# Graph network on one core: the front of the attention layers in one stage, relu at the reads

## The chip, the cores and the metric

One Trainium2 chip, one core. The metric is the device time of one execution in microseconds (us), as the median of several. Engines: PE is TensorE's matmuls and PEld its weight loads, DVE is VectorE, ACT is ScalarE, POOL is GpSimd; SP (SyncE) only issues DMAs here. [...]

## The reference, cut to what matters

A graph of 3125 nodes (padded to 25 blocks of 128 rows) with 256 features and 50000 edges passes through four sublayers, each on a layer norm with relu of the running `x`. The last two hold four attention layers: three in the third sublayer (g0, g1, g2) and one in the fourth (g3, with a self loop for each node and a bias).

```python
feat = (h @ W).reshape(N, H, D)                      # 4 heads of 64
el = jnp.sum(feat * al[None], axis=-1)
er = jnp.sum(feat * ar[None], axis=-1)
e = jax.nn.leaky_relu(el[src] + er[dst], 0.2)
a = softmax of e over the edges of one dst
out = jax.ops.segment_sum(a[:, :, None] * feat[src], dst)
if residual: out = out + h                           # g0 and g1
h = jax.nn.relu(out)                                 # g0 to g2
```

## The kernel before, in words

The edges were turned once into a dense 3200 x 3200 table of counts in DRAM. `gat_layer` (L1604) runs one attention layer, as four stages one after the other; a stage is an `nc.Block()` with a program for each engine, and all engines meet at its end before the next begins.

1. `project` (L226, tag g?p). SP loads the weights and two attention vectors; DVE multiplies and reduces them to 8 more weight columns (L333, L338). Then for each of 25 blocks: PE turns two 128x128 parts of `h` (L290), ACT copies them from PSUM (L316), PE multiplies them with the 264 columns (L305; each f32 product is two matmuls with a weight load each), DVE copies 256 features (L347) and 8 terms (L349) from PSUM. For g3 POOL adds the bias to `x` meanwhile (L272).
2. `attention_terms` (L1252, g?t). From the terms er and el: extremes over the nodes (POOL's all-reduce, L1284), four exponentials on ACT, er turned by PE (L1288), copied (L1319) and written to DRAM (L1278).
3. `weighted_features` (L1338, g?w). Ten items (5 groups of 5 blocks, 2 sides): DVE multiplies features by exponentials (L1361) and sets a column (L1363), ACT rounds to bf16 (L1390), DVE takes the rest (L1370), ACT rounds it (L1393), DVE takes the last part (L1374). The result is `parts`.
4. `attend` (L1398, g?a). SP loads the er rows (L1429) and the table's columns (L1425). 28 items (7 chunks of target blocks, 4 heads), each of 7 units: ACT makes a mask by sigmoid (L1489), DVE splits it in two (L1568, L1574), PE multiplies both with `parts` (L1462, L1464), 5000 matmuls in all, ACT takes the sums from PSUM (L1480), DVE scales and adds (L1515 to L1552). Four mask slots and two PSUM halves tie the engines together. On ACT and DVE all is unrolled; on PE the four wide chunks are the passes of one hardware loop (L1467) with four items in its body, the three narrow chunks those of a second (L1470). At the end one instruction takes the relu of all of `h` (L1601, g0 and g1) or adds it to `x` (L1599, g2).

`step` and `link`: `link` makes DVE wait for its own last instruction.

Of the kernel before, what the change touches and what calls it, by code (L numbers as in the profile page):

```python
# [15 lines left out]
P = 128  # L16
# [14 lines left out]
H = 4  # L31
D = 64
# [193 lines left out]
def project(nc, tag, h, kk, weights, width, out, ident, stacked=None, loaded=None, attention=None, shared=None,  # L226
# [8 lines left out]
    full = width + (2 * H if attention or shared is not None else 0)  # L235
    with ExitStack() as ctx:
# [16 lines left out]
        def _(sync):  # L253
# [8 lines left out]
            if attention:  # L262
                for k in range(2):
                    sync.dma_start(vectors[:, k, :], attention[k].rearrange("h (o d) -> o (h d)", o=1).to_broadcast([P, width])).then_inc(w_in, 16)
# [14 lines left out]
        def _(pe):  # L279
# [5 lines left out]
            for n in range(NB + 2):  # L285
# [6 lines left out]
                if n == 1:  # L292
                    if stacked:
                        pe.wait_ge(w_ready, 3)
                    elif attention:
                        pe.wait_ge(w_ready, 2)
                    elif loaded is None:
                        pe.wait_ge(w_in, 16)
                if n >= 2:
                    b = n - 2  # L300
                    pe.wait_ge(turn_copied, b + 1)
                    if b >= UN:
                        pe.wait_ge(taken, (b - UN + 1) * (2 if attention else 1))
# [15 lines left out]
        def _(dve):  # L319
# [10 lines left out]
            if attention:  # L330
                dve.wait_ge(w_in, 48)
                for k in range(2):
                    dve.tensor_tensor(products[:, k], w[:, :, 0:width], vectors[:, k:k + 1, :].to_broadcast([P, kk, width]),  # L333
                                      ALU.mult).then_inc(w_multiplied, 1)
# [5 lines left out]
            for n in range(NB):  # L340
                dve.wait_ge(made, n + 1)
                own = width if attention else full
                if added:
                    dve.wait_ge(bias_added, n // BG + 1)
                    dve.tensor_tensor(out[:, n, 0:own], out[:, n, 0:own], ps_o[:, n % UN, 0:own], ALU.add).then_inc(taken, 1)
                else:
                    dve.tensor_copy(out[:, n, 0:own], ps_o[:, n % UN, 0:own]).then_inc(taken, 1)  # L347
                if attention:
                    dve.tensor_copy(attention[2][:, :, n, :], ps_o[:, n % UN, width:full].rearrange("p (k h) -> p k h", k=2)).then_inc(taken, 1)  # L349
            dve.wait_ge(taken, NB * (2 if attention else 1))  # L350
# [901 lines left out]
def attention_terms(nc, tag, ident, t, er_rows):  # L1252
# [4 lines left out]

    with ExitStack() as ctx:
        s = Scope(nc, ctx, tag)
        ext = s.sb("ext", [P, 12], F32)  # L1260
# [7 lines left out]
        ps = s.ps("ps", [P, 512])  # L1268
        step_s, ext_ready, ext_done, er_turned, er_copied, er_out, exps = (s.sem(n) for n in (
# [417 lines left out]
```

## Time and profile before

| what | us |
|---|---|
| median of 3 runs | 4582.62 (4581.59 to 4592.7) |
| the profiled execution's own time | 4589.54 |
| its span | 4587.8 |
| PE, PEld busy | 2683.6, 2338.9 |
| DVE, ACT, POOL busy | 3300.8, 2458.8, 1498.3 |
| mean granted clock | 0.78 |

The four attention layers fill the span from 2146.9 us to about 4573 us. A row of the stage table gives a stretch in us from the span's start, its length, each engine's busy time with its instructions, the granted clock and the DMA share. A row of the timeline gives a start, a time that covers all of its instructions (x4: four of them), the engine, the line, output and inputs, and in brackets how long the engine had been idle and what ended that.

### The profile page before, as it was taken

To read this page: it belongs to the slowest core of one execution; us is meant where nothing else is said; L and a number is where in the kernel's file an instruction comes from. 1 tells how busy PE (TensorE), PEld (TensorE's weight loads), DVE (VectorE), ACT (ScalarE), POOL (GpSimd) and SP (SyncE) were. 2 spreads that over 40 slices of the span, in tenths; PEclk is the share of its full clock that TensorE was granted. 3 is DMA by queue.
4 is the path that set the end of the run, shared out by engine and by line. 5 is a ranking of instruction groups with operands and counts; after the bars stand their busy time and mean duration, and the time that the engine had idled before them with its cause. 6 is when DMAs were issued, how large, how long until landed. Compare 5 with 4: busy or idle time off the path is not lost. (4 is left out here: it accounts for less than half of the span.)

```text
span 4587.8 us, 75546 instructions
## 1 busy us (share of the span) xinstructions
PE 2683.6 (58%) x26874; PEld 2338.9 (51%) x26874; DVE 3300.8 (72%) x5736; ACT 2458.8 (54%) x4684; POOL 1498.3 (33%) x1226
## 2 busy tenths in 40 slices
PE   2223222058600566564399974889847888639997
PEld 2112111034400334333399874878837888538887
DVE  4999666043300677776799987889977889779997
ACT  3223222000200544442699975878948889669997
POOL 0777788866667777770000000000000000100000
PEclk8555555579855666666799997999978999879999
DMA  6223232266100222220121211121102121012111
GB/s 265 33 33 49 33 33 9 0 159 163 45 17 18 51 50 50 49 46 5 39 71 43 57 33 37 44 71 36 55 5 75 42 64 56 10 39 66 47 56 58
DMA packets 330204, 242.67 MB, mean 53 GB/s; under 512 B 86728, under 2 KB 318410, under 8 KB 328906
## 3 DMA queue, kind: packets, MB, share of 16 engines
q1 hardware_dynamic: 246474, 188.80, 14.0%
q0 software_dynamic: 82304, 29.95, 6.8%
q10 hardware_dynamic: 1152, 20.58, 1.1%
q8 instruction: 133, 2.18, 0.2%
q14 instruction: 141, 1.16, 0.1%
HBM read 211.56 MB, written 27.68 MB: 52 GB/s over the span
## 5 line engine op out<-in xcount | busy, mean ns | idle before, releaser
L484 POOL DMA_INDIRECT table<-adj_value,adj_cell x392 | 620.8, 1584 | 198.7 <-issue 190.0
L1462 PE MATMUL g1a_ps<-g_parts,g1a_pos 128*128 128x195 bf16 x2500 | 440.0, 251 | 123.5 <-DVE g1a_side L1574 115.7
L1462 PE MATMUL g2a_ps<-g_parts,g2a_pos 128*128 128x195 bf16 x2500 | 436.8, 250 | 120.9 <-DVE g2a_side L1574 99.8
L985 POOL DMA_INDIRECT l_row<-node_rows,l_rec x416 | 460.4, 1107 | 132.8 <-issue 126.1
L1462 PE MATMUL g3a_ps<-g_parts,g3a_pos 128*128 128x195 bf16 x2500 | 431.4, 248 | 107.5 <-DVE g3a_side L1574 106.5
L1462 PE MATMUL g0a_ps<-g_parts,g0a_pos 128*128 128x195 bf16 x2500 | 430.4, 248 | 105.8 <-DVE g0a_side L1574 104.9
L704 DVE TENSOR_SCALAR_CACHE_REDUCE adj_same<-adj_rows,adj_key 128x1792 bf16<-128x1792 f32 (+1 forms) x392 | 448.7, 1209 | 30.3 <-issue 13.7
L999 PE MATMUL l_ps<-l_value,l_hot 128*128 128x260 f32 x832 | 345.4, 577 | 181.8 <-issue 92.9
L1489 ACT ACTIVATE g1a_side<-g1a_er,g_elb 128x512 f16<-128x512 f32 (+1 forms) x700 | 407.8, 663 | 76.0 <-PE g1a_ps L1464 71.8
L539 PE MATMUL adj_ps<-adj_pair,adj_same 128*128 128x2 bf16 x2940 | 133.7, 165 | 532.8 <-DVE adj_same L704 530.1
L1489 ACT ACTIVATE g2a_side<-g2a_er,g_elb 128x512 f16<-128x512 f32 (+1 forms) x700 | 407.8, 664 | 69.9 <-PE g2a_ps L1464 65.7
L1464 PE MATMUL g1a_ps<-g_parts,g1a_side 128*128 128x195 bf16 x2500 | 440.0, 251 | 0.0
L1464 PE MATMUL g2a_ps<-g_parts,g2a_side 128*128 128x195 bf16 x2500 | 436.7, 250 | 0.0
L130 POOL DMA_INDIRECT records<-rec,place x392 | 384.4, 981 | 157.3 <-issue 115.3
L1489 ACT ACTIVATE g3a_side<-g3a_er,g_elb 128x512 f16<-128x512 f32 (+1 forms) x700 | 407.9, 664 | 46.4 <-PE g3a_ps L1464 42.0
L1489 ACT ACTIVATE g0a_side<-g0a_er,g_elb 128x512 f16<-128x512 f32 (+1 forms) x700 | 407.9, 664 | 44.0 <-PE g0a_ps L1464 39.5
L1464 PE MATMUL g3a_ps<-g_parts,g3a_side 128*128 128x195 bf16 x2500 | 431.4, 248 | 0.0
L1464 PE MATMUL g0a_ps<-g_parts,g0a_side 128*128 128x195 bf16 x2500 | 430.4, 248 | 0.0
L539 PEld LDWEIGHTS adj_ps<-adj_pair,adj_same 128*128 128x128 bf16 x2940 | 111.7, 105 | 555.4 <-issue 551.6
L1042 ACT ACTIVATE l_tmp<-l_row,l_rec 128x64 f32<-128x64 f32 x416 | 102.1, 333 | 517.6 <-DMA l_row<-node_rows,l_rec 517.6
L999 PEld LDWEIGHTS l_ps<-l_value,l_hot 128*128 128x128 f32 x832 | 219.6, 283 | 278.4 <-issue 184.2
L1462 PEld LDWEIGHTS g1a_ps<-g_parts,g1a_pos 128*128 128x128 f16 x2500 | 246.8, 99 | 141.6 <-issue 138.3
(380 smaller groups left out, 6413.4 us busy)
## 6 DMA issues: line engine op xcount, KB each, us to landing
gcn_cols<-table SPq DMA_DIRECT2D x24, 1600.0 KB, 8.2
adj_rows<-key_rows SPq DMA_DIRECT2D x28, 896.0 KB, 4.4
table<-zeros ACTq DMA_DIRECT2D x8, 2512.5 KB, 27.3
g0a_cols<-table SPq DMA_DIRECT2D x8, 1024.0 KB, 5.5
g1a_cols<-table SPq DMA_DIRECT2D x8, 1024.0 KB, 5.4
g2a_cols<-table SPq DMA_DIRECT2D x8, 1024.0 KB, 6.1
g3a_cols<-table SPq DMA_DIRECT2D x8, 1024.0 KB, 5.4
l_row<-node_rows,l_rec POOLq DMA_INDIRECT x416, 2.6
```

What stands on the lines that cost most here:

```text
L130: pool.indirect_dma_start(out=records.dram, out_offset=bass.IndirectOffsetOnAxis(records.place[:, t:t + 1], 0), in_=records.rec[:, t, :], ...
L484: pool.indirect_dma_start(out=table.rearrange("(w o) -> w o", o=1), out_offset=bass.IndirectOffsetOnAxis(cell[:, u, k:k + 1], 0), in_=valu ...
L539: last = pe.matmul(ps[:, u, 2 * k:2 * k + 2], same[:, r * GT + k, :], equal, start=(j == 0 and k == 0), stop=False, skip_group_check=True)
L704: dve.tensor_scalar(same[:, r * GT + j:(r + 1) * GT, :].rearrange("p k q -> p (k q)"), rows[:, u, j * P:GT * P], key[:, bass.ds(n * GT + j ...
L985: pool.indirect_dma_start(out=row[:, u, k, :], out_offset=None, in_=node_rows, in_offset=bass.IndirectOffsetOnAxis(rec[:, j, 0:1].bitcast( ...
L999: pe.matmul(ps[:, j % BANKS, 0:MW], hot[:, g % 2, k, :], value[:, g % 2, k, :], start=True, stop=True).then_inc(summed, 1)
L1042: last = act.activation(tmp[:, v, k, :], row[:, u, k, D:2 * D], ACT.Copy, scale=rec[:, j, 3:4])
L1462: pe.matmul(bank[:, 0:HW], pos[:, slot, b - b0, j * P:(j + 1) * P], parts[:, b, 0, k, :], start=(b == 0), stop=False, skip_group_check=True)
L1464: last = pe.matmul(bank[:, HW:2 * HW], side[:, slot, b - b0, j * P:(j + 1) * P], parts[:, b, 1, k, :], start=False, stop=(b == NB - 1), sk ...
L1489: last = act.activation(side[:, slot, b - b0, 0:width], er[:, n % 2, 0:width], ACT.Sigmoid, bias=t["elb"][:, b, k:k + 1], scale=STEEP)
```

## The change

The four stages become two. A new `gat_terms` holds `project`, `attention_terms` and `weighted_features`; `attend` stays. Within it:

- PE turns all of `h` first, two blocks at a time, and makes the 8 term columns of all 25 blocks (8-column products) four pairs behind; only then come the 256-column features, from the turned blocks that are kept. After the first five blocks PE turns er.
- ACT takes the turned blocks from PSUM with relu, in pairs. DVE copies all terms at once, and multiplies the features straight from PSUM, so that the 25 feature copies and 25 term copies are gone. `whole` has three slots, and the rest is taken in place.
- SP loads the first chunk's table columns and the first er rows in this stage, and ACT ends it with one sigmoid. The bias of g3 is added to `x` by DVE.
- The relu of `h` over all features is gone: the next layer takes it where it reads `h` (the turned copy, and the residual add as a scalar_tensor_tensor with max). In g2 each item adds its part to `x`.

```diff
@@ in gat_terms, SP
+            sync.dma_start(w[:, :, 0:256], ...)            # and the two vectors, the bias
+            for g in range(len(GROUPS)):
+                columns.load_cols(sync, g, 0)
             sync.wait_ge(er_copied, 1)
             sync.dma_start(er_rows, er_t[0:NB * H, :]).then_inc(er_out, 16)
             sync.wait_ge(er_out, 16)
+            columns.load_er(sync, 0)
+            columns.load_er(sync, 1)
@@ PE (BEHIND = 4, PAIRS of blocks)
+            for m in range(len(PAIRS) + BEHIND):
+                if m < len(PAIRS):
+                    if m >= 3:
+                        pe.wait_ge(turn_copied, m - 2)
+                    for b in PAIRS[m]:
+                        for k in range(2):
+                            at = m % 3 * 512 + b % 2 * 256 + k * P
+                            last = pe.transpose(ps_o[:, 1, at:at + P], h[:, b, k * P:(k + 1) * P], ident[:])
+                    last.then_inc(turn_ready, 1)
+                if m >= BEHIND:
+                    if m == BEHIND:
+                        pe.wait_ge(w_ready, 2)
+                    pe.wait_ge(turn_copied, m - BEHIND + 1)
+                    for b in PAIRS[m - BEHIND]:
+                        for k in range(2):
+                            last = pe.matmul(ps_e[:, b * 2 * H:(b + 1) * 2 * H], turned[:, b, k * P:(k + 1) * P], w[:, k, 256:full],
+                                             start=(k == 0), stop=(k == 1))
+            last.then_inc(terms_made, 1)
+            for b in range(NB):
+                if b >= 10 and b % 5 == 0:
+                    pe.wait_ge(scaled, 2 * (b // 5 - 1))
+                for k in range(2):
+                    last = pe.matmul(ps_o[:, b // 5 % 2, ...], turned[:, b, ...], w[:, k, 0:256], start=(k == 0), stop=(k == 1))
+                if b % 5 == 4:
+                    last.then_inc(features_made, 1)
+                if b == 4:
+                    pe.wait_ge(terms_copied, 1)
+                    pe.transpose(ps_e[0:NB * H, 256:256 + P], er..., ident[:]).then_inc(er_turned, 1)
@@ ACT, before the exponentials, and at the end
+            for m, pair in enumerate(PAIRS):
+                act.wait_ge(turn_ready, m + 1)
+                act.activation(turned[:, pair[0]:pair[-1] + 1, :]..., ps_o[:, 1, ...], ACT.Relu).then_inc(turn_copied, 1)
...
+            act.activation(first_sign[:], elb[:, 0, 0:1], ACT.Sigmoid).then_inc(sign_loaded, 1)
@@ DVE
+            if x is not None:
+                for g in range(NG): dve.tensor_tensor(rows, rows, bias_all[:].to_broadcast([P, BG, 256]), ALU.add)
+            dve.wait_ge(terms_made, 1)
+            dve.tensor_copy(t["er_el"][:], ps_e[:, 0:NB * 2 * H]...).then_inc(terms_copied, 1)
...
             def column(n):
+                dve.wait_ge(features_made, g + 1)
+                dve.wait_ge(exps, side + 1)
+                if n >= 3:
+                    dve.wait_ge(lo_done, n - 2)
+                dve.tensor_tensor(whole[:, n % 3, ...], ps_o[:, g % 2, 0:5 * 256]..., spread(weight...), ALU.mult)
@@ attend, add and the end
-                    step.add(dve.tensor_tensor(h[:, rows, at], total[:, 0:nblk, 0:D], h[:, rows, at], ALU.add))
+                    step.add(dve.scalar_tensor_tensor(h[:, rows, at], h[:, rows, at], 0.0, total[:, 0:nblk, 0:D], ALU.max, ALU.add))
+                else:
+                    step.add(dve.scalar_tensor_tensor(last_x[:, rows, at], total[:, 0:nblk, 0:D], 0.0, last_x[:, rows, at], ALU.max, ALU.add))
...
-                if last_x is not None:
-                    dve.scalar_tensor_tensor(last_x[:], h[:], 0.0, last_x[:], ALU.max, ALU.add).then_inc(finished, 1)
-                else:
-                    dve.tensor_scalar(h[:], h[:], 0.0, None, ALU.max).then_inc(finished, 1)
```

## Rows read from the trace of the kernel before

**Rows 1.** Stage table: first stage to attend's first matmul, g0 to g3; GB/s last.
```profile
2146.90:2252.30 105.40, 31.49 (x151) 25.51 (x151) 64.99 (x111) 46.38 (x64) 0.39 (x1) 0.63 0.13 38
2736.90:2837.60 100.70, 31.90 (x152) 25.89 (x153) 65.00 (x111) 46.43 (x64) 0.36 (x1) 0.64 0.13 39
3354.70:3453.00 98.30, 30.57 (x151) 24.98 (x152) 65.00 (x111) 46.41 (x64) 0.36 (x1) 0.66 0.13 41
3985.70:4090.20 104.50, 30.40 (x151) 24.76 (x151) 65.85 (x116) 46.43 (x64) 14.72 (x6) 0.65 0.13 39
```

**Rows 2.** Stage table, g1's front in four: products, terms, weighted features, attend's start.
```profile
2744.40:2775.90 31.50, 30.50 (x146) 24.99 (x146) 12.43 (x50) 8.56 (x23) 0.00 (x0) 0.90 0.00 1
2775.90:2780.40 4.50, 0.29 (x1) 0.13 (x1) 2.89 (x14) 2.40 (x5) 0.36 (x1) 0.71 0.05 13
2780.40:2825.00 44.60, 0.00 (x0) 0.00 (x0) 43.61 (x40) 25.88 (x20) 0.00 (x0) 0.50 0.00 0
2825.00:2837.60 12.60, 0.02 (x1) 0.05 (x2) 3.59 (x3) 8.85 (x14) 0.00 (x0) 0.50 0.88 266
```

**Rows 3.** Stage table, attend from its first to its last matmul, g0 to g3.
```profile
2252.30:2728.30 476.00, 436.27 (x5000) 419.72 (x5000) 441.95 (x605) 430.38 (x716) 0.00 (x0) 1.00 0.17 50
2837.60:3346.00 508.40, 446.24 (x5000) 427.17 (x5000) 442.47 (x605) 430.57 (x715) 0.00 (x0) 0.96 0.16 48
3453.00:3955.50 502.50, 442.55 (x5000) 425.01 (x5000) 433.86 (x578) 430.61 (x716) 0.00 (x0) 0.97 0.17 49
4090.20:4568.60 478.40, 437.46 (x5000) 420.36 (x5000) 444.94 (x626) 430.32 (x715) 0.00 (x0) 0.99 0.17 50
```

**Rows 4.** Timeline of PE at g1's first return to the wide loop's top.
```profile
2919.91 0.32 PE L1462 MATMUL g1a_ps<-g_parts,g1a_pos 128*128 128x195 bf16 x1 [5.83 <-DVE g1a_side L1574]
```

**Rows 5.** DMA view, instruction queues (packets, MB), g1's wide passes 2 to 4, 2913.9:3167.3.
```profile
q8 instruction: 27, 0.44, 0.8%
```

**Rows 6.** The same for g0's wide passes 2 to 4, 2331:2549.5; no other instruction queue.
```profile
q14 instruction: 6, 0.05, 0.1%
```

**Rows 7.** Stage table, a stretch inside g1's second wide pass.
```profile
2934.50:2993.30 58.80, 54.59 (x637) 53.37 (x635) 55.30 (x70) 53.06 (x82) 0.00 (x0) 1.00 0.17 51
```

**Rows 8.** DMA view, instruction queue of PE in the same stretch.
```profile
q8 instruction: 5, 0.08, 0.6%
```

**Rows 9.** Timeline of PE in g1's `project`: f32 matmuls at clock 0.5 and at 1.0.
```profile
2737.00 1.08 PE L290 MATMUL g1p_ps_t<-ident,h 128*128 128x128 f32 x4 [8.74 <-PEq L1398]
2744.88 1.97 PE L305 MATMUL g1p_ps_o<-g1p_w,g1p_turned 128*128 128x264 f32 x4
...
2752.97 0.38 PE L290 MATMUL g1p_ps_t<-ident,h 128*128 128x128 f32 x2
2753.18 1.06 PE L305 MATMUL g1p_ps_o<-g1p_w,g1p_turned 128*128 128x264 f32 x4
```

**Rows 10.** Timeline of PE, the smallest matmuls with a load each, clock 0.5.
```profile
1499.13 0.59 PE L1007 MATMUL l_ps_m<-l_diag,l_ones 4*128 4x4 f32 x2 [1.02 <-DVE l_diag L1125]
600.07 0.35 PE L539 MATMUL adj_ps<-adj_pair,adj_same 128*128 128x2 bf16 x8 [0.82 <-DVE adj_same L704]
```

**Rows 11.** Timeline, two starts of the same step in g1's weighted features.
```profile
2789.39 1.48 DVE L1361 TENSOR_TENSOR g1w_whole<-g_feat,g_u 128x1280 f32<-128x1280 f32 x1
2793.72 1.48 DVE L1361 TENSOR_TENSOR g1w_whole<-g_feat,g_u 128x1280 f32<-128x1280 f32 x1
```

**Rows 12.** Timeline: g0's terms, DVE after the all-reduce.
```profile
2192.05 0.16 DVE L1322 TENSOR_TENSOR g0t_mid<-g0t_ext_all 128x4 f32<-128x4 f32 x1 [5.10 <-POOL g0t_ext_all L1284]
```

**Rows 13.** Timeline: g1's first sigmoids of attend.
```profile
2830.03 9.91 ACT L1489 ACTIVATE g1a_side<-g1a_er,g_elb 128x512 f16<-128x512 f32 x16 [3.46 <-DMA g1a_er<-er_rows]
```

**Rows 14.** Groups by line: DVE with one operand in PSUM (busy us, mean ns).
```profile
L1161 DVE TENSOR_TENSOR l_acc<-l_acc,l_ps 128x260 f32 x416 | 176.6, 425 | 59.9 <-PE l_ps L999 16.9 <-DVE l_acc L1161 1.7 <-issue 0.7
```

**Rows 15.** Timeline: the relu at the ends of g0 and g2.
```profile
2732.97 3.49 DVE L1601 TENSOR_SCALAR h<-h 128x6400 f32<-128x6400 f32 x1
...
3960.27 6.83 DVE L1599 SCALAR_TENSOR_TENSOR x<-h,x 128x6400 f32<-128x6400 f32 x1 [0.46 <-DVE h L1544]
```

More of the change, by code:

```diff
@@ L223, with project @@
 UN = 4
-def project(nc, tag, h, kk, weights, width, out, ident, stacked=None, loaded=None, attention=None, shared=None,
+def project(nc, tag, h, kk, weights, width, out, ident, stacked=None, loaded=None, shared=None,
             added=False, biased=None, records=None):
-    full = width + (2 * H if attention or shared is not None else 0)
+    full = width + (2 * H if shared is not None else 0)
     with ExitStack() as ctx:
@@ L341, in _ @@
                 dve.wait_ge(made, n + 1)
[L342 removed]
                 if added:
                     dve.wait_ge(bias_added, n // BG + 1)
[L345 removed]
+                    dve.tensor_tensor(out[:, n, 0:full], out[:, n, 0:full], ps_o[:, n % UN, 0:full], ALU.add).then_inc(taken, 1)
                 else:
[L347 to L350, printed above, removed]
+                    dve.tensor_copy(out[:, n, 0:full], ps_o[:, n % UN, 0:full]).then_inc(taken, 1)
+            dve.wait_ge(taken, NB)
 def zero_table(nc, zeros, table, table_zero):
@@ L1249, with gat_terms @@
 assert set(WIDTHS[:WIDE]) == {WIDTHS[0]} and set(WIDTHS[WIDE:]) == {WIDTHS[WIDE]}
-def attention_terms(nc, tag, ident, t, er_rows):
+def gat_terms(nc, tag, h, weights, att_src, att_dst, t, parts, er_rows, columns, ident, x=None, bias=None):
+    full = 256 + 2 * H
     with ExitStack() as ctx:
         s = Scope(nc, ctx, tag)
+        turned = s.sb("turned", [P, NB, 256], F32)
+        w = s.sb("w", [P, 2, full], F32)
+        whole = s.sb("whole", [P, 3, 5, H, DW], F32)
+        spare = whole[:].rearrange("p a b h d -> p (a b h d)")
+        vectors = spare[:, 0:512].rearrange("p (v n) -> p v n", v=2)
+        products = spare[:, 512:1536].rearrange("p (v k n) -> p v k n", v=2, k=2)
+        bias_all = s.sb("bias_all", [P, 1, 256], F32) if x is not None else None
         ext = s.sb("ext", [P, 12], F32)
@@ L1540, in divide @@
                 rows, at, k, nblk = places(n)
-                plain = loops is None and not residual
                 dve.wait_ge(step.sem, step.n)
-                to = h[:, rows, at] if plain else total[:, 0:nblk, 0:D]
-                step.add(dve.tensor_tensor(to, total[:, 0:nblk, 0:D], spread(rden[:, 0:nblk], nblk, D), ALU.mult))
+                step.add(dve.tensor_tensor(total[:, 0:nblk, 0:D], total[:, 0:nblk, 0:D], spread(rden[:, 0:nblk], nblk, D), ALU.mult))
             def add(n):
@@ L1613, in gat_layer @@
         parts = s.sb("parts", [P, NB, 2, H, HW], BF16)
-        with ExitStack() as inner:
-            feat = h if x is not None else inner.enter_context(nc.sbuf_tensor(tag + "_feat", [P, NB, 256], F32))
-            project(nc, tag + "p", h, 2, weights, 256, feat, ident, attention=(att_dst, att_src, t["er_el"]),
-                    biased=(x, bias) if x is not None else None)
-            attention_terms(nc, tag + "t", ident, t, er_rows)
-            weighted_features(nc, tag + "w", feat, t, parts)
-        attend(nc, tag + "a", table, t, parts, er_rows, h, ident, residual, x, last_x)
+        columns = Columns(s, table, er_rows)
+        gat_terms(nc, tag + "t", h, weights, att_src, att_dst, t, parts, er_rows, columns, ident, x, bias)
+        attend(nc, tag + "a", columns, t, parts, h, ident, residual, x, last_x)
 def program(nc, a, out):
```

162 lines of the change are left out of this document (83 added, 79 removed).

## The prediction

> **What bounds the kernel now.** I read the stage table first, since the mean of the span mixes unlike parts. The change touches the four attention layers only. From the start of a layer's first stage to the first matmul of `attend` pass 105.4, 100.7, 98.3 and 104.5 us [rows 1], 408.9 together. PE is busy for about 31 us in each, DVE for 65, ACT for 46: it is a chain of stages, in which one engine after the other sets the pace. In g1 [rows 2] the products take 31.5 us (PE busy for 30.5), the terms 4.5, the weighted features 44.6 (DVE busy for 43.6), the start of `attend` 12.6 with hardly any work on PE. Ahead of these stand 7.5 us for the weights and their extra columns.
>
> Then comes `attend`: 476.0, 508.4, 502.5 and 478.4 us [rows 3] for nearly the same busy times. g0 and g1 run the same code on equal shapes, so their 32.4 us have another cause. In g1 PE stood still for 5.83 us as it came back to the loop's top, though the mask that it is said to wait for was made in time [rows 4]. The DMA view has the cause: in the wide passes 2 to 4 of g1 PE's instruction queue fetched 27 packets of 16 KB [rows 5], in those of g0 none (q8 is missing there) [rows 6]. So PE keeps a loop body in a local memory if it can; in g0 it can, in g1 it can't, and then each return to the top fetches anew and stands, and the granted clock falls (0.96 over the loops, against 1.00) [rows 3].
>
> **Where the loops will lie.** This decides 32 us per layer, so it comes before the change's own terms. A body of the wide loop has 4 items of 400 loads and matmuls and 16 others, and 2 at the end: 1666 instructions. A packet holds about 256: five packets came while 1272 loads and matmuls ran [rows 7, 8], with about 50 others 264 each. So the body is 6.5 packets long: it touches 7 of them if its top lies at most 126 instructions behind a border, else 8. From one layer's top to the next PE's stream has 1666 + 1269 (narrow loop) + 300 (`project`) + 2 + 21 double waits + some 12 for stages and loop set-up, about 3270, which is 12 packets and 198. If 7 packets stay resident and 8 don't, g0's top must lie at 0 to 44 for the pattern fits, doesn't, doesn't, fits [rows 3] to come out: 0 to 44, then 198 more, 140 more, 82 more, each modulo 256. All four agree, which is why I trust it.
>
> [...]
>
> The change adds to PE per layer 100 loads and 100 matmuls for the separate terms, one wait, and takes 21 waits and 4 stage instructions: +176. g0's top goes to 176 to 220 (doesn't fit), and with a stride of 118 the others go to 38 to 82 (fits), 156 to 200 (doesn't), 18 to 64 (fits). So two layers stall again, g0 and g2 instead of g1 and g2. Net: g0 +32.4, g1 -32.4, nothing over the kernel. My count would have to be wrong by more than 18 for the first of these to change.
>
> **The change, part by part,** worked out for g1.
>
> 1. Weights and extra columns: as before, 7.5 us (g0 7.8, g2 6.8, g3 7.6). The table's columns are issued behind them on SP's queue, so nothing that PE waits for stands behind them; er's write waits longer than their issue takes. By then five pairs are turned.
> 2. Left to do for the terms: 30 turns and 100 small matmuls with a load each. At clock 0.5 four turns took 1.08 us, a start every 0.22; at 1.0 it is 0.11 [rows 9]. A small matmul is not in the trace. Nearest: f32, 4 columns, two in 0.59 us of some 0.35 each, a start every 0.24, their loads every 0.17; bf16 with 2 columns, eight in 0.35 us, a start every 0.03 [rows 10]. The bounds are 0.03 and 0.24; I take 0.19, near the f32 row, because load and type are the same. 30 x 0.215 + 100 x 0.19 = 25.4 us (9.5 to 30.5) at the low clock. Does the clock rise? In g1 the clock rose between the two pairs of [rows 9], 3 to 6 us after the 264-column matmuls had begun back to back; here only the turns stream many columns, a third of the time. The small matmuls of [rows 10] ran at 0.5, but in bursts, so they prove little. I take it that it stays low.
> 3. Features of the first five blocks: 20 matmuls of 256 columns, a start every 0.44 us at 0.5 and 0.22 at 1.0 [rows 9]. With a rise after 5 us: 6.9 us (4.4 to 8.8). Other groups hide: PE needs at most 8.8 us for one, DVE 8.7 for the two items that use it, and there are two buffers.
> 4. er turned, copied and the chain to the first item: 2.9 us, the links of the terms stage less its extremes, which now hide behind step 3. So does POOL's late answer in g0 (5.10 us) [rows 12] and g3.
> 5. Ten items of 4.33 us [rows 11]. DVE is their bound and its four instructions stay. The copies and their 25 x 2 instructions vanish, but they lay beside PE's products, so they give nothing themselves. Reading PSUM costs nothing extra: 425 ns for 260 elements [rows 14], the size's usual time. New is that DVE waits for its own `low` before each item from the fourth: 7 x 0.1 by the overlap of neighbouring instructions. 44.6 us with the end (43 to 50).
> 6. `attend`'s start: er, columns and the sigmoid's table are there, so sigmoids start 0.3 us after the stage instead of 5.0 [rows 2, 13]. The first matmul comes 7.5 us after them as before, set by eight sigmoids and three DVE steps: late next is ACT. With the barrier 8.5 us instead of 13.3.
>
> Sum for g1: 7.5 + 25.4 + 6.9 + 2.9 + 44.6 + 8.5 = 95.8, against 100.7. g0 96.1 against 105.4, g2 95.1 against 98.3, g3 95.9 against 104.5. Together -26.0 us.
>
> 7. The relu: g0 and g1 lose 3.5 us each at their ends [rows 15]; ACT's relu takes the copy's place and scalar_tensor_tensor runs at the rate of the tensor_tensor that it replaces (6.83 us for 6400 elements). g2 loses 6.9, but each of its 28 items gains an add, for which I take g1 against g2, 5.9 us [rows 3], and 0.4 at the end. Together -7.6.
> 8. The bias of g3 goes from POOL (14.3 us, hidden [rows 1]) to DVE, some 7.4 us in the wait for the terms: hidden, and if the terms came at once 7.4 us late.
>
> Sum: -26.0 - 7.6 = -33.6 us on the profiled execution's 4589.5: 4555.9. That one is 6.9 above the median of 4582.6, so I forecast 4549.
>
> **The rivals.**
>
> A. The clock is high during the terms. For it: PE is never idle there. Against: most instructions stream 8 columns. Then step 2 takes 17.5 us and step 3 4.4: 7.9 + 2.6 less per layer, 1.7 given back in g0 to POOL: -40, in all 4509. [...]
>
> B. Small matmuls cost 0.24 us, and the clock doesn't rise in step 3: 5 + 1.9 per layer, +27: 4576, no change that can be told. For it: the MATMUL starts in [rows 10].
>
> C. Slower: the layout. If PE's stream grows by some 25 to 60 instructions less or more than I count, so that g1's and g3's bodies touch 8 packets as well, each return stalls there too: +32.4 and +30 [rows 3, 4]. -33.6 + 62 = +29: 4611. It decides once both more layers stall; one alone gives 4580.
>
> D. The layout falls well: g0 and g2 fit too, -62: 4487.
>
> E. The early loads don't help, because the eight sigmoids and not the DMA set the first matmul. The rows say that both do, in turn [rows 13]; it would give back 4.7 x 4: 4568.
>
> **How the numbers follow.** Forecast (with E's share) 0.47, A 0.25, B 0.13, C 0.08, D 0.07. A measurement of this kernel can tell about 0.3%, 14 us, from no change. Faster by more: nearly all of the forecast, A, D and a third of B, 0.8; within: 0.13; slower: most of C and unnamed costs of DVE's reads from PSUM, 0.07. The range leaves out C and D: 4495 to 4582.
>
> **What would show it.** In the changed profile: PE's instruction queue fetches 27 packets in wide passes 2 to 4 of g0 and g2 and none in g1's and g3's; `attend` takes near 508 in g0 and 476 in g1. In each front the granted clock is 0.5 through the 8-column matmuls, which start every 0.17 to 0.24 us. The first weighted item starts about 43 us into the stage, items follow every 4.4 us, and the first sigmoid comes 0.3 us after `attend` begins. The prediction fails if the terms run at clock 1.0, if another set of layers stalls, or if an item takes over 5 us.

## The result, and the profile after

The changed kernel takes 4551.5 us (median of 6 runs, 4547.6 to 4559.1), the kernel before 4580.8 in the same session (6 runs): 0.9942 of it, 95% interval 0.9926 to 0.9959, so 29 us less. The forecast was 4549, in a range of 4495 to 4582. The profiled span is 4547.8 us, 40.0 less than that of before; the profiled execution of before stood 9 us above its median (4589.5), that of the changed kernel 2 below. I sum against the profiles first, and come back to the difference in the experiments. Two executions at a much lower mean clock (5214.9 us at 0.60 and 4759.0 at 0.70) are left out of every time below.

Stage table of the changed kernel: the four fronts (window, length, then busy time and count of PE, PE's loads, DVE, ACT and POOL, granted clock, DMA share, GB/s), as in [rows 1]:

```profile
2143.95:2242.50 98.55, 58.22 (x251) 52.56 (x252) 53.22 (x62) 44.64 (x53) 0.40 (x1) 0.67 0.15 45
2751.60:2849.75 98.15, 57.75 (x251) 52.34 (x252) 53.23 (x62) 44.86 (x53) 0.36 (x1) 0.66 0.15 45
3330.70:3430.00 99.30, 57.50 (x251) 52.24 (x252) 53.22 (x62) 44.83 (x53) 0.37 (x1) 0.67 0.14 44
3951.10:4050.70 99.60, 58.51 (x251) 52.83 (x251) 61.08 (x72) 44.89 (x53) 0.37 (x1) 0.67 0.14 46
```

Together 395.6 us against 408.9: 13.3 less, where 26.0 were forecast. DVE's busy time fell from 65 to 53 (the copies are gone). PE's rose from 31 to 58: there are 100 more matmuls with a load each, and the stretch that holds them, 26.8 us, runs at the low clock throughout.

The same view, g1's front cut as the prediction's steps cut it: weights, terms, group 0, turn of er with the chain, the ten items, `attend`'s start:

```profile
2751.60:2760.70 9.10, 4.52 (x21) 4.14 (x21) 2.48 (x4) 2.98 (x5) 0.00 (x0) 0.50 0.64 195
2760.70:2787.50 26.80, 26.80 (x130) 26.80 (x130) 0.00 (x0) 5.84 (x9) 0.00 (x0) 0.50 0.24 76
2787.50:2793.90 6.40, 6.40 (x22) 5.31 (x22) 1.21 (x5) 0.00 (x0) 0.36 (x1) 0.66 0.00 0
2793.90:2796.58 2.68, 2.68 (x14) 2.33 (x13) 1.96 (x10) 0.46 (x2) 0.00 (x0) 1.00 0.07 19
2796.58:2841.50 44.92, 17.36 (x70) 13.76 (x68) 43.99 (x41) 28.05 (x24) 0.00 (x0) 0.79 0.04 12
2841.50:2849.75 8.25, 0.00 (x0) 0.00 (x1) 3.59 (x4) 7.52 (x13) 0.00 (x0) 0.50 0.00 0
```

Two rows are off: the weights take 9.10 us (forecast 7.5), the terms 26.80 (25.4). The rest stands within 0.5. The longest waits of g1's front on DVE, and SP's queue beside the first (start, duration, engine and line, operation, idle time before and what ended it):

```profile
2758.14 1.29 DVE L1371 TENSOR_TENSOR g1t_whole<-g1t_w,g1t_whole 128x512 f32<-128x512 f32 x2 [6.97 <-DMA g1t_whole<-in_L_gnn_al]
...
2787.77 0.36 DVE L1382 COPY g_er_el<-g1t_ps_e 128x200 f32<-128x200 f32 x1 [27.14 <-PE g1t_ps_e L1320]
...
2794.42 0.29 DVE L1390 COPY g1t_er_t<-g1t_ps_e 100x128 f32<-100x128 f32 x1 [5.37 <-PE g1t_ps_e L1333]
```

```profile
2752.58 0.42 SPq L1287 DMA_DIRECT2D g1t_whole<-in_L_gnn_al  x1
2753.05 5.02 SPq L1460 DMA_DIRECT2D g_cols<-table  x3
```

ACT's first sigmoids, as in [rows 13]:

```profile
2842.23 9.91 ACT L1543 ACTIVATE g1a_side<-g_er,g_elb 128x512 f16<-128x512 f32 x16 [0.76 <-PEq L1503]
```

The table's columns go out right behind the vector for which DVE waits 6.97 us, and the DMA engines are busy for 0.64 of the stretch of 9.10 us.

`attend`, g0 to g3, as in [rows 3]:

```profile
2242.50:2746.20 503.70, 444.85 (x4999) 426.31 (x5000) 442.26 (x605) 430.59 (x715) 0.00 (x0) 0.97 0.16 48
2849.75:3325.40 475.65, 436.08 (x5000) 419.92 (x5000) 441.82 (x605) 430.33 (x715) 0.00 (x0) 1.00 0.17 49
3430.00:3927.70 497.70, 441.63 (x5000) 424.54 (x5000) 442.10 (x605) 430.62 (x715) 0.00 (x0) 0.98 0.16 48
4050.70:4528.40 477.70, 436.78 (x4999) 419.95 (x5000) 444.82 (x626) 430.36 (x715) 0.00 (x0) 1.00 0.17 49
```

The slow layers have changed places: g0 and g2 now, g1 and g2 before. The DMA view, instruction queues, of g0's wide passes 2 to 4 has 27 packets on q8 where [rows 6] had none:

```profile
q8 instruction: 27, 0.44, 0.8%
q14 instruction: 5, 0.04, 0.1%
```

The timeline of PE at the first return to the loop's top has the stall in g0 and g2, as [rows 4] had it in g1, and the stage table shows the granted clock at 0.50, the lower of the two levels in the records (0.5 and 1.0), in the last 3 us of the stall and for 4 to 7 us behind it:

```profile
2324.08 0.32 PE L1516 MATMUL g0a_ps<-g_parts,g0a_pos 128*128 128x195 bf16 x1 [5.93 <-DVE g0a_side L1628]
...
3511.72 0.32 PE L1516 MATMUL g2a_ps<-g_parts,g2a_pos 128*128 128x195 bf16 x1 [5.90 <-DVE g2a_side L1628]
```

```profile
2320.90:2331.10 10.20, 5.99 (x36) 5.19 (x37) 3.05 (x5) 1.78 (x3) 0.00 (x0) 0.50 0.11 27
3508.70:3515.50 6.80, 3.78 (x24) 3.53 (x25) 2.92 (x4) 1.27 (x1) 0.00 (x0) 0.50 0.11 27
```

The books of the two profiled executions, each stretch taken from its first to the end of its last instruction (the windows of `attend` above end up to 0.3 us before that): fronts -13.5, ends of the layers (the relus) -14.0 (5.15, 5.16 and 23.24 us against 8.69, 8.69 and 30.20), `attend` -9.6 (1955.7 against 1965.4), what lies ahead of the layers -2.9, sum -40.0.

### The profile page after: what moved, and what is told of

The parts are those of the page before. It is cut to its first block and busy times, and to the rows that moved or that the text cites. A ratio compares the mean times of both kernels' runs of the same rounds, so it can differ in the third digit from the quotient of the medians.

```text
span 4547.8 us, 75899 instructions
## 1 busy us (share of the span) xinstructions
PE 2791.8 (61%) x27274; PEld 2449.8 (54%) x27274; DVE 3256.6 (72%) x5570; ACT 2452.3 (54%) x4640; POOL 1484.2 (33%) x1221
## 5 line engine op out<-in xcount | busy, mean ns | idle before, releaser
L1516 PE MATMUL g1a_ps<-g_parts,g1a_pos 128*128 128x195 bf16 x2500 | 430.5, 248 | 67.1 <-DVE g1a_side L1628 66.2
L1543 ACT ACTIVATE g0a_side<-g_er,g_elb 128x512 f16<-128x512 f32 (+1 forms) x700 | 407.8, 663 | 68.9 <-PE g0a_ps L1518 67.4
L1543 ACT ACTIVATE g2a_side<-g_er,g_elb 128x512 f16<-128x512 f32 (+1 forms) x700 | 407.8, 663 | 62.7 <-PE g2a_ps L1518 61.2
L1543 ACT ACTIVATE g3a_side<-g_er,g_elb 128x512 f16<-128x512 f32 (+1 forms) x700 | 407.9, 663 | 43.1 <-PE g3a_ps L1518 41.5
L1518 PE MATMUL g1a_ps<-g_parts,g1a_side 128*128 128x195 bf16 x2500 | 430.5, 248 | 0.0
L1543 ACT ACTIVATE g1a_side<-g_er,g_elb 128x512 f16<-128x512 f32 (+1 forms) x700 | 407.8, 663 | 41.0 <-PE g1a_ps L1518 39.4
```

Source lines behind the costliest of these rows:

```text
L1516: pe.matmul(bank[:, 0:HW], pos[:, slot, b - b0, j * P:(j + 1) * P], parts[:, b, 0, k, :], start=(b == 0), stop=False, skip_group_check=True)
L1518: last = pe.matmul(bank[:, HW:2 * HW], side[:, slot, b - b0, j * P:(j + 1) * P], parts[:, b, 1, k, :], start=False, stop=(b == NB - 1), sk ...
L1543: last = act.activation(side[:, slot, b - b0, 0:width], er[:, n % 2, 0:width], ACT.Sigmoid, bias=t["elb"][:, b, k:k + 1], scale=STEEP)
```

## The experiments

All edits are to the changed kernel unless it says otherwise; those from er's turn on also have the shift by 131 of the first experiment, so they are compared with that shifted kernel. Ratios are to the kernel before on the same chip (it took 4563 to 4578 us on the chips used), with the 95% interval. Up to g0's first stage the executions differ by as much as 12 us (that stage began between 2139 and 2151 us) though the code there is the same, so stages are compared by their own windows. The 2.9 us ahead of the layers are such a difference, and not the change's.

### Is it the layout? Three shifts

```diff
+PAD = {'g0': 131, 'g1': 131, 'g2': 131, 'g3': 131}
@@ gat_terms, PE, behind the turn of er
+            for _ in range(2 * PAD[tag[0:2]]):
+                pe.wait_ge(w_ready, 2)
```

Two such waits in a row become one instruction; the traces count 132 more per layer, these 131 and one branch. They stand where PE waits for the first masks anyway.

> The changed kernel with 131 instructions on TensorE (waits on a semaphore that has long reached its value) set once in each layer, behind the turn of er, where TensorE waits some 50 us for the first relus: they only move the loop body in instruction memory, by the same amount in each layer's code. Layout theory: the body of g0 and of g2 lies over one block of 256 instructions more than what stays in memory, so TensorE fetches in each pass and stands at clock 0.5 for 7 to 10 us behind each return; with the shift all four lie as in g1 and g3. Then the q8 packets in wide passes 2 to 4 of g0 and g2 are gone, the granted clock there is 1.0, attend of g0 falls from 503.9 to about 476 and of g2 from 497.9 to about 476: about 50 us less than the changed kernel, about 4500 us. Rival: g0 and g2 are slow by something else (the x adds in g2, the DMA load at the start), then the time stays at 4551 within 5 us, or only the fetches go and the time falls by less than 20.

The kernel before, with the same waits (on `scaled`) in the stage of the weighted features, 30, 50, 50 and 50 instructions:

> The kernel before with the same kind of shift (30 instructions in the first layer, 50 in the others, on TensorE ahead of the weighted features), so that by the layout theory the bodies of g1 and g2 fit too. Layout theory: attend of g1 falls from 508.4 to about 478, of g2 from 502.5 to about 472, g0 and g3 stay: about 55 us less than before, about 4525 us. Against the changed kernel with all four fitting (about 4500) this gives the change free of layout: about -27 by the fronts and relus as measured (13.3 from the fronts and 13.7 from the tails). Rival: if the layout had favoured the changed kernel, the difference of the two shifted kernels is below 15 us; if layout is not what slows the two layers, both shifted kernels keep their times.

And the control, the changed kernel with almost as many instructions added (0, 127, 127, 127), placed so that no body fits:

> The changed kernel with 127 such instructions in g1, g2 and g3 and none in g0, so that by the layout theory no layer's body fits: fetches and falls of the clock in passes 2 to 4 of all four layers, attend of g1 and g3 about 500 and 502 instead of 475.8 and 477.8, about 50 us more than the changed kernel, about 4602 us. Rival (something else slows g0 and g2): 4551 within 5 us.

Measured: all fit 4498.4 us, ratio 0.9849 (0.9833 to 0.9866); before, all fit 4527.8, 0.9911 (0.9894 to 0.9928); none fits 4587.5, 1.0044 (1.0028 to 1.0059). `attend` of g0 and g2 in the first:

```profile
2239.20:2715.00 475.80, 435.97 (x5000) 420.02 (x5000) 441.74 (x605) 430.29 (x715) 0.00 (x0) 1.00 0.17 49
...
3399.60:3875.30 475.70, 436.18 (x5000) 419.93 (x4999) 441.71 (x605) 430.22 (x715) 0.00 (x0) 1.00 0.17 49
```

of g1 and g2 in the shifted kernel before:

```profile
2835.40:3310.80 475.40, 435.95 (x5000) 419.71 (x4998) 441.64 (x605) 430.19 (x715) 0.00 (x0) 1.00 0.17 50
3417.50:3894.40 476.90, 436.62 (x5000) 420.35 (x4999) 433.25 (x578) 430.29 (x715) 0.00 (x0) 0.99 0.17 51
```

of g1 and g3 in the control, and its q8 row for g1's wide passes 2 to 4:

```profile
2845.10:3342.40 497.30, 441.75 (x4998) 424.36 (x4999) 442.04 (x605) 430.71 (x716) 0.00 (x0) 0.98 0.16 48
...
4066.40:4564.30 497.90, 442.45 (x4998) 424.96 (x4999) 445.37 (x626) 430.63 (x715) 0.00 (x0) 0.98 0.16 48
```

```profile
q8 instruction: 27, 0.44, 0.7%
```

131 instructions in each layer speed g0 and g2 up by 28 and 22 us, and 127 in each of three layers slow g1 and g3 down by 22 and 20. It is where the body lies, not what was added. A layer that doesn't fit costs 20 to 33 us in its profile, in three returns, each with a stall of 5.5 to 7.2 us (a return that fits has a gap of 0.5 to 1.1) and 6.8 to 10.2 us at half the clock. The price goes by the latter: g1 and g3 of the control had three times 6.8 us and lost 22 and 20, g1 of before three times 10.2 and lost 33. A return alone doesn't bring a fetch: the shifted changed kernel has not one q8 packet in the three returns of any layer.

The pair of shifted kernels is also the fair comparison of the change: 4498.4 (4495.7 to 4501.5) against 4527.8 (4523.6 to 4531.6) on one chip is -29.4 us, ratio of the ratios 0.9937, near the plain pair's -29.3. So the layout gave and took about equally, as the prediction had it, to within the 8 us or so that the plain pair's interval leaves. Taken apart by the ratios, each difference good to some 11 us, the two layers that don't fit cost the kernel before 41 us (1 less 0.9911, of 4570), the changed one 43 (0.9942 less 0.9849), and the control's two more 47. In the shifted pair's profiles the fronts differ by 10.6 us, the ends by 14.0, `attend` by 1.2 and what lies ahead of the layers by 6.7; the change's own part is the first three, 25.8.

Where do the bodies lie? The traces record PE's waits and branches beside its loads and matmuls. From the top of one layer's wide loop to the next, with each loop body counted once, they have 3268, 3272 and 3266 instructions before and 3444, 3444 and 3446 with the change: 176, 172 and 180 more, where the prediction counted 176. Between 1196 and 2313 us of the changed kernel, where PE's code runs straight up to g0's loop, 4620 such instructions lie between the first and the last of 19 packets on q8, 257 for each of the 18 steps. Counted from g0's top before, modulo 256, the tops lie at these places; a star marks a layer with 27 packets on q8 in its three returns, and the others have none:

| kernel | g0 | g1 | g2 | g3 |
|---|---|---|---|---|
| before | 0 | 196* | 140* | 78 |
| changed | 176* | 36 | 152* | 14 |
| changed, all fit | 52 | 44 | 36 | 30 |
| before, all fit | 31 | 22 | 13 | 6 |
| changed, none fits | 176* | 164* | 152* | 142* |

What lies from 0 to 78 fits, what lies from 140 to 196 doesn't. That 7 packets stay and 8 don't was my estimate, from the body's 1666 instructions, some 256 in a packet and the pattern of [rows 3]. Its 127 places for a body that fits agree with all twenty tops, but no top lies between 79 and 139 or beyond 196, so the runs don't show where the border is. What exactly decides is open.

### The weights: who delays the vectors

```diff
@@ gat_terms, SP
-            for g in range(len(GROUPS)):
-                columns.load_cols(sync, g, 0)
             ...
             columns.load_er(sync, 0)
             columns.load_er(sync, 1)
+            for g in range(len(GROUPS)):
+                columns.load_cols(sync, g, 0)
```

> The changed kernel with the loads of the first chunk's table columns put behind those of er on SP's queue, instead of ahead of the projection. The prediction's first step gave the weights 7.5 us and they take 9.1: the table columns are issued right behind the vectors that the weights wait for. Theory: they share the DMA engines with the vectors, and with them out of the way the weights' end comes back to 7.5, and the whole time falls by 4 x 1.6 = 6.4 us to about 4545; the first item is not later, since the columns land during the features. Rival 1: the vectors are late by themselves (their own issue), the weights stay at 9 us and the time at 4551. Rival 2: the columns now land after the er turn and the items start later by 1 to 3 us a layer: 4555 to 4562.

Measured: 4538.5 us, 0.9935 (0.9915 to 0.9955), on a chip where the changed kernel's ratio of 0.9942 gives 4543.8. DVE's wait for the vectors in g1:

```profile
2753.49 1.29 DVE L1371 TENSOR_TENSOR g1t_whole<-g1t_w,g1t_whole 128x512 f32<-128x512 f32 x2 [5.44 <-DMA g1t_whole<-in_L_gnn_al]
```

and the stage table from g1's start to its first term, with a DMA share of 0.24 where it was 0.64:

```profile
2748.53:2756.03 7.50, 4.50 (x20) 4.13 (x21) 2.48 (x4) 2.98 (x5) 0.00 (x0) 0.50 0.24 70
```

From the stage's start to the first term passed 7.55, 7.48, 6.79 and 8.04 us, against 9.67, 9.01, 10.13 and 9.89: 8.8 less over the four layers. The prediction had said 7.8, 7.5, 6.8 and 7.6. So nearly the whole of this step's error is the columns' transfer beside the vectors'. The items didn't start later for want of columns. That the transfers hold each other up in the DMA engines is my reading of the busy share (0.64 with them side by side, 0.24 without), and no run shows it: the edit takes the columns off the queue as well, so it doesn't part engines from queue. The whole time can't tell 5 us from nothing; the windows can.

### er's turn ahead of the features

```diff
             last.then_inc(terms_made, 1)
+            pe.wait_ge(terms_copied, 1)
+            pe.transpose(ps_e[0:NB * H, 256:256 + P], er..., ident[:]).then_inc(er_turned, 1)
             for b in range(NB):
                 ...
-                if b == 4:
-                    pe.wait_ge(terms_copied, 1)
-                    pe.transpose(ps_e[0:NB * H, 256:256 + P], er..., ident[:]).then_inc(er_turned, 1)
```

> The changed kernel with all four layers shifted to fit (4498 us, 0.9849 of before), and with er's turn ahead of group 0's features instead of behind them. In the changed kernel DVE stands 5.37 us on that turn although the all-reduce is back at 2789.4 in g1, and the ten items start 2.7 us behind group 0. Theory: the chain (copy, mid, cen, exp, 2.2 us) now runs beside group 0's features, TensorE pays about 0.5 us for waiting on the copy of the terms, and the first item starts about 0.4 us behind group 0: 2 us less a layer, 8 us in all, 4490, ratio 0.983. Rival: the turn and its wait leave TensorE idle and its clock rises later, or the items are then held by the features of group 1: the gain is under 2 us in all.

Measured: 4498.7 us, 0.9822 (0.9787 to 0.9857), from three executions. The interval is wide enough to hold both theories. The windows decide: the fronts take 96.9, 97.4, 97.1 and 96.9 us against the shifted changed kernel's 98.7, 98.7, 99.2 and 98.5, 6.7 less. In g1 (whole timeline, cut to DVE's copy of the terms, the chain's first link and the first item):

```profile
2766.53 0.37 DVE L1383 COPY g_er_el<-g1t_ps_e 128x200 f32<-128x200 f32 x1 [27.14 <-PE g1t_ps_e L1320]
...
2768.20 0.16 DVE L1393 TENSOR_TENSOR g1t_mid<-g1t_ext_all 128x4 f32<-128x4 f32 x1 [0.19 <-POOL g1t_ext_all L1301]
...
2774.30 1.49 DVE L1414 TENSOR_TENSOR g1t_whole<-g1t_ps_o,g_u 128x1280 f32<-128x1280 f32 x1 [4.05 <-issue]
```

The chain is over by 2770.3, and DVE then stands for 4.05 us, in which PE makes group 0 (the view names no releaser). The gain is 1.3 to 2.1 us a layer, not 2.7, because PE now stands for the terms' copy and group 0 comes later.

### Why the terms run at the low clock: wide matmuls among them

```diff
@@ gat_terms, PE, behind the terms of each pair
+                    if m - BEHIND >= 3:
+                        b, k = divmod(m - BEHIND - 3, 2)
+                        feature = pe.matmul(ps_o[:, 0, b * 256:(b + 1) * 256], turned[:, b, ...], w[:, k, 0:256], ...)
...
-            for b in range(NB):
+            for b in range(5, NB):
```

> As the run with the turn ahead, but the ten matmuls of 256 columns of group 0 are put one by one behind each of the terms' last ten pairs, so that the small matmuls never run alone. It tests the prediction's rival of a high clock in the terms: they ran at granted clock 0.50 throughout, with 8-column matmuls at 0.21 us; the clock came 4.4 us after the 256-column matmuls began. If the clock does follow the wider matmuls, it rises inside the terms, small matmuls fall toward 0.12 to 0.15 us, the terms and group 0 together take 26 to 29 us instead of 33, and the first item comes 2 to 6 us earlier in each layer than in the changed kernel: 4474 to 4490. If it stays at 0.50, the two take 33 us as before, and then the copy, the all-reduce and the chain stand bare (4.5 us) behind them: 1.8 us a layer later than the shifted changed kernel, 4505, 15 us above the run with the turn ahead.

Measured: 4515.8 us, 0.9866 (0.9839 to 0.9892); terms and group 0 in g1:

```profile
2741.88:2776.78 34.90, 34.90 (x148) 32.75 (x149) 0.00 (x0) 5.84 (x9) 0.00 (x0) 0.50 0.16 51
```

The edit stands on the run with the turn ahead. It spreads ten products of 256 columns, which the trace shows as twenty matmuls with a load each. PE is busy without a gap and the granted clock stays at 0.50 from end to end, in all four layers. The fronts take 101.4 to 102.2 us, 19.0 more in all than with the turn ahead alone (15 expected): the first theory fell, the second held.

### The relus, put back

```diff
@@ attend, add (g0 and g1; g2: no add, divide writes h)
-                    step.add(dve.scalar_tensor_tensor(h[:, rows, at], h[:, rows, at], 0.0, total[:, 0:nblk, 0:D], ALU.max, ALU.add))
+                    step.add(dve.tensor_tensor(h[:, rows, at], h[:, rows, at], total[:, 0:nblk, 0:D], ALU.add))
@@ attend, the end
+                if last_x is not None:
+                    dve.scalar_tensor_tensor(last_x[:], h[:], 0.0, last_x[:], ALU.max, ALU.add).then_inc(finished, 1)
+                else:
+                    dve.tensor_scalar(h[:], h[:], 0.0, None, ALU.max).then_inc(finished, 1)
```

> The changed kernel with all four layers shifted to fit, with the relus back where they stood before: plain adds in g0 and g1 and one relu over h at the end of each, and for g2 no add for each item but one over last_x at the end. The prediction put this part at -7.6 us: -3.5, -3.5, -6.9 for the ends and +5.9 for g2's per-item adds on a busy VectorE. The traces showed ends of -3.4, -3.4 and -6.9, and g2's attend at 475.7 us with the adds in the shifted kernel, as g1's 475.7. Theory: the adds cost nothing, and the relu part is worth the whole 13.7: 4498 + 13.7 = 4512, with g2's attend unchanged at 475.7. Rival, as predicted: g2's attend falls by 5.9 without the adds and the time is 4506.

Measured: 4516.6 us, 0.9867 (0.9839 to 0.9894). From the start of the last matmul of g0 to g1's stage 9.04 us instead of 5.51, the same in g1, and 30.19 instead of 23.59 behind g2: 13.7 in all. g2's `attend` without the per-item adds:

```profile
3414.90:3891.20 476.30, 435.97 (x4998) 419.84 (x4999) 433.50 (x578) 430.41 (x715) 0.00 (x0) 1.00 0.17 49
```

476.3 without them, 475.7 with them (the shifted changed kernel, above). DVE is busy for 8.2 us less and it buys nothing. The 13.7 us of the relus are the whole of it. The other 4.5 of the 18 us between the medians lie inside the intervals.

### The edits so far together

> All that has shown or promised a gain, together: the shift, the turn ahead, and the table columns' loads behind er's. With the columns behind, the weights took 7.5, 7.5, 6.8 and 8.0 us instead of 9.7, 9.0, 10.1 and 9.9: 8.9 us less. If the gains add up: 4498 - 8.9 - 8 = 4481, ratio 0.981. Rival: er's loads and the columns now stand nearer to the first sigmoid and the products, and attend starts later by what the turn saved: 4489.

These are the shift, the late columns and the turn ahead, without the spread group. Measured: 4488.5 us, 0.9807 (0.9781 to 0.9832). In us that is the rival's 4489, but on a chip where the kernel before is slower too; the ratio is the 0.981 of the first theory, and so are the windows: fronts of 93.9, 94.5, 94.0 and 95.9, 16.7 us less than in the shifted kernel, 16.9 expected. The two add up.

### Why the terms run at the low clock: more columns in each

```diff
@@ gat_terms; w is laid out with the eight terms' columns first, er's turn goes to ps_e[:, 384:512]
-                            last = pe.matmul(ps_e[:, b * 2 * H:(b + 1) * 2 * H], turned[:, b, ...], w[:, k, 256:full],
+                            last = pe.matmul(ps_e[:, b * 2 * H:b * 2 * H + 64], turned[:, b, ...], w[:, k, 0:64],
```

> The changed kernel with all four layers shifted to fit (4498 us), and with terms' matmuls of 64 columns instead of 8: behind the eight columns of the terms stand 56 of the features, whose results the next block's overwrite, so that the output stays as it is. What is open: the terms took 26.69 us in every layer of every run, at granted clock 0.50, and ten matmuls of 256 columns spread among them did not raise it. Theory 1: a small matmul's 0.21 us are its two weight loads at the low clock, and columns are free up to the time of a load; then 64 columns leave the terms at 26.7 us and the clock at 0.50, and the time at 4498 within 5. Theory 2: the chip grants the high clock by the columns streamed and these count among them, then the clock rises inside the terms, they fall to 14 to 20 us, and the time by 25 to 50 us. Theory 3: columns cost from the first on (64 columns at a quarter of the 0.64 us of a cold 256-column matmul are 0.16 us): the terms grow by 5 us or more in each layer, 4518 or above.

> As the 64-column run, with 128 columns. Theory 1 (loads alone set the pace, the clock stays): 128 columns at half of the cold 256-column matmul's 0.64 us are 0.32 us, more than 0.21, so the terms grow to about 35 to 40 us a layer and the time to 4530 to 4550. Theory 2 (the columns raise the clock): at the high clock a 128-column matmul costs about half of the warm 0.35 us, below 0.21, and the terms end at 18 to 24 us, the time 10 to 35 us below 4498.

Measured: 64 columns 4459.5 us, 0.9776 (0.9757 to 0.9795); 128 columns 4448.0, 0.975 (0.9731 to 0.9769). From the start of the first term's matmul to that of the last pass 21.2, 16.5, 17.7 and 17.7 us with 64 columns, 16.0, 17.0, 16.4 and 16.0 with 128, and 26.69 in each layer of the shifted kernel with 8. The timeline of PE in g1, first the changed kernel:

```profile
2770.66 1.72 PE L1320 MATMUL g1t_ps_e<-g1t_w,g1t_turned 128*128 128x8 f32 x8
2772.22 1.09 PE L1312 MATMUL g1t_ps_o<-ident,h 128*128 128x128 f32 x4
```

with 64 columns:

```profile
2730.36 1.81 PE L1320 MATMUL g1t_ps_e<-g1t_w,g1t_turned 128*128 128x64 f32 x8
2731.96 1.06 PE L1312 MATMUL g1t_ps_o<-ident,h 128*128 128x128 f32 x4
...
2734.15 1.00 PE L1320 MATMUL g1t_ps_e<-g1t_w,g1t_turned 128*128 128x64 f32 x8
2734.99 0.60 PE L1312 MATMUL g1t_ps_o<-ident,h 128*128 128x128 f32 x4
```

and with 128:

```profile
2722.61 1.92 PE L1320 MATMUL g1t_ps_e<-g1t_w,g1t_turned 128*128 128x128 f32 x8
2724.32 1.04 PE L1312 MATMUL g1t_ps_o<-ident,h 128*128 128x128 f32 x4
...
2726.52 1.06 PE L1320 MATMUL g1t_ps_e<-g1t_w,g1t_turned 128*128 128x128 f32 x8
2727.41 0.60 PE L1312 MATMUL g1t_ps_o<-ident,h 128*128 128x128 f32 x4
```

At the low clock eight matmuls with their loads take 1.56 us from start to start (2770.66 to 2772.22) with 8 columns, 1.60 with 64 and 1.71 with 128. The columns cost almost nothing; that the loads set the pace fits this, and no run takes them away to show it. That half of the first theory stands. But with more columns the clock comes up inside the terms (5, 8, 8 and in g0 15 us into them with 64 columns, 3 to 5 with 128) and stays up, and the same work then takes 0.84 and 0.89 us. So the second theory decides the time, and the first one's "clock stays" fell; why g0 took 15 us is open. The first theory's growth to 35 us for 128 columns fell too. It was worked out from 0.64 us for a cold matmul of 256 columns, which is how long one lasts; they start every 0.43 us at that clock (group 0 in g1), and half of that is the 0.21 measured. With 128 columns the gain is larger than the second theory had it (16 to 17 us where 18 to 24 were expected, and a time 50 us lower, 45 by the ratios, where 10 to 35 were). The stage table of the terms in g1 with 64 columns has a mean granted clock of 0.84, where the changed kernel has 0.50 with PE just as busy:

```profile
2727.80:2744.20 16.40, 16.40 (x130) 16.40 (x130) 0.00 (x0) 5.84 (x9) 0.00 (x0) 0.84 0.37 119
```

The group behind them gains as well: from the last term to the first item 6.9 us instead of 9.3 to 9.6 in the shifted kernel. With 128 columns the fronts take 86.0, 86.7, 86.3 and 85.6, 50.5 us less than with 8.

By this view's busy column PE and its loads are at 26.80 of 26.80 us in the changed kernel's terms, and the granted clock is 0.50. So PE is never idle there, as rival A argued, and yet the clock isn't high, and its 4509 didn't come. What differs between these two runs and the shifted kernel, whose terms run at 0.50 as well, is the columns and, for their sake, the order of the weights' columns.

### All together

> All edits that gave something, together: the shift, the table columns' loads behind er's, er's turn ahead of group 0, and the terms' matmuls of 128 columns. The 128 columns alone took the terms from 26.69 to 16.3 us and the way from the last term to the first item from 9.4 to 6.9 (4448 us, 0.975 of before). If the parts add up: the weights' 9.7 come to 7.5 (-2.2), and of the 6.9 the chain of some 2 us goes beside the features (-1.5 to -2), about 4 us a layer, 16 in all: 4432, ratio 0.9715, fronts of about 82 us. Rival: with the terms' end earlier, the weights come free while the turns and the vectors' transfers still run, the clock rises later and the all-reduce becomes what the first item waits for: fronts of 85 to 86 and 4445, no better than the wide terms alone.

Here are the shift, the late columns, the turn ahead and the 128 columns. Measured: 4438.3 us, 0.9698 (0.9677 to 0.9719). Fronts 81.1, 82.0, 82.0 and 83.8, where about 82 were expected and 85 to 86 by the rival. g1's in weights, terms, way to the first item, items, start:

```profile
2711.17:2718.62 7.45, 4.04 (x20) 3.83 (x20) 2.48 (x4) 2.94 (x5) 0.00 (x0) 0.75 0.25 73
2718.62:2734.48 15.86, 15.80 (x129) 15.80 (x130) 0.00 (x1) 5.85 (x9) 0.00 (x0) 0.90 0.01 1
2734.48:2739.95 5.47, 5.01 (x25) 4.29 (x25) 3.26 (x15) 1.12 (x4) 0.37 (x1) 1.00 0.13 33
2739.95:2784.80 44.85, 19.24 (x80) 15.74 (x78) 43.86 (x40) 27.28 (x22) 0.00 (x0) 0.79 0.26 82
2784.80:2793.13 8.33, 0.00 (x0) 0.00 (x0) 3.73 (x4) 7.57 (x14) 0.00 (x0) 0.50 0.00 0
```

The parts add up: fronts of 328.8 us against the changed kernel's 395.6, and `attend` 1905.9 against 1955.7. It beats both kernels: 0.9698 of before where the changed kernel is 0.9942, about 112 us less. More than half of what is left of a front, 44.85 of 82.0 us, is DVE's ten items.

## Why the prediction was right, and where it wasn't

- The layout came out as said: g0 and g2 don't fit, g1 and g3 do. The traces bear out the count behind it (3266 to 3272 instructions from top to top and 172 to 180 more, against 3270 and 176), and that nothing is left over the kernel. That 7 packets stay and 8 don't was an estimate and agrees with all twenty tops, but the runs show only 0 to 78 kept and 140 to 196 not. Where the border lies, and with it whether 18 was the right margin for the count, is not shown.
- Its price of 32.4 us a layer was read off one profiled execution, and a dear one: its clock was low for 10.2 us in four of six returns, and its two layers lost 33 and 26 us (508.4 and 502.5 against 475.4 and 476.9 in the shifted kernel), those of the changed kernel 28 and 22. The ratios over all runs give 20 to 23 a layer, good to some 5. The profiles have 8 us of layout in the change's favour; the ratios can't tell that from nothing.
- Step 1, weights: wrong by 9.0 us in all. The sentence that failed is that nothing PE waits for stands behind the columns on SP's queue. It is true of the order on the queue, but the columns' transfers start while the vectors' are under way, and DVE waits longer for the vectors. Moving the columns brought 8.8 of it back.
- Step 2, terms: 25.4 forecast, 26.8 measured, 5.7 in all. A small matmul costs 0.195 to 0.20 us where I took 0.19, a turn 0.22 where I took 0.215. That the clock stays low was right, and rival A false for 8 columns. That PE is never idle in the terms, its argument, is true and didn't raise the clock: the loads alone were busy for all of these 26.8 us, and only more columns brought it up. The guess of 0.19 lay between bounds of 0.03 and 0.24 and came within 5%; the rows gave no more than the bounds.
- Steps 3 and 4: 9.8 forecast, 9.1 in g1, 2.7 less in all. Steps 5 and 6: 53.1 forecast, 53.2 measured. The items' stretch with DVE's new wait took 44.92 us where 44.6 were forecast, and the product that reads PSUM 1.49 us against 1.48 in [rows 11].
- Step 7: the ends as said (-14.0 against -13.9). The term of g2's adds was mis-sized: 5.9 forecast, nothing measured, because it was read off g1 against g2 in [rows 3], two layers that both stalled, and by different amounts (33 and 26 us). The difference was the layout's, not the adds'.
- Step 8: the bias is hidden in g3 (DVE busy for 61.08 us instead of 53.22, the front 99.60 against g2's 99.30).
- Rival E, that the early loads don't help, is false: the first sigmoid comes after an idle time of 0.76 us, and `attend`'s start takes 8.25 us against 12.6.

Against the sum of -33.6 the profiles gave +12.5 in the fronts, -6.4 in the relus (-14.0 for -7.6), -9.6 in `attend` (8 of it layout) and -2.9 ahead of the layers: -40.0. Half of the fronts' gain didn't come, and a mis-sized term of the relus, the layout's chance and what lies ahead of the layers made up for it. The mechanisms were right but for the columns' loads beside the vectors' and g2's adds; that the total lies within 3 us of the forecast 4549 is luck.

## What to carry to other kernels

A large loop body, here of 1666 instructions, can have a place in the code where it is kept and one where each return fetches it anew, so an edit anywhere ahead of it can cost or give 20 to 33 us a loop, as here: before judging a change, look at the instruction queue in the returns, shift both kernels by idle instructions, and compare those. Price such an effect by the times of many executions; one profiled execution had it at 33 and 26 us a layer, the ratios over all runs at 20 to 23. When a stretch of small matmuls runs at half the clock though PE is never idle, try giving each more columns, as long as its start-to-start time hardly grows; here 120 useless columns took 50 us off the fronts. And a transfer moved early is not free: check what the path waits for in that very stretch.

## What the runs showed of the hardware

- The granted clock stayed at 0.50 over 26.8 us of f32 matmuls with 8 columns, PE busy throughout, and over 34.9 us with twenty matmuls of 256 columns spread among them; with 64 or 128 columns in each it rose within the stretch, after 3 to 15 us.
- An f32 matmul with its 128-column load starts nearly as soon after the last with 64 columns as with 8, and a tenth later with 128: every 0.195, 0.20 and 0.214 us at a granted clock of 0.50, and 0.105 and 0.111 for 64 and 128 columns at 1.0.
- A body of 1666 instructions is kept or fetched anew at each return according to its place in the code: no packet on PE's instruction queue with its top at 0 to 78, counted as above, or 27 in three passes with its top at 140 to 196, with a stall of 5.5 to 7.2 us and 6.8 to 10.2 us of half clock at each return.
- Three loads of table columns issued right behind a vector's load lengthened the wait for the vector from 5.44 to 6.97 us in g1.
